# Vision transformer block on eight cores: the early hops issued from ScalarE's queue, the last image's transposed scores in two pairs of banks, and new orders

## What was changed

The hops of the first four images move from SyncE's list to ScalarE's, and VectorE packs shift 1, which is hopped, ahead of shift 0, which isn't. For the last image (pair 7, m = 1) the transposed scores of units 1 and 3 are written to the banks of the plain scores, with a semaphore of their own, and unit 2 waits for the exponential of unit 0. The constants' load goes behind the first pixels. All five lists are ordered anew; the first run of zero products goes from 45 to 35. The diff, cut to its core:

```diff
-        score_t_done = sem("score_t_done")
+        score_t_done, beside_done = sem("score_t_done"), sem("beside_done")
...
+        def last_image(n, m):
+
+            return n == PAIRS - 1 and m == 1
+
+        def banks_of(n, m, u):
+
+            return SA if last_image(n, m) and u % 2 else ST
...
-            def hop_early(n, m):
-
-                if n == 0 and m == 0:
-                    sp.wait_ge(half_set, 1)
-                for s in range(1, SHIFTS):
-                    sp.wait_ge(early_packed[n][m][s], 1)
-                    sp.dma_start(x_pack[n % 2][ROWS * s:ROWS * (s + 1), m, 0:steps(s), :],
-                                 stage_of(m, s)[:, 0:steps(s), :]).then_inc(early_hop[n][m], 16)
...
-            load_tokens(); load(0, 0); load(0, 1); load_embedding(); hop_early(0, 0); load_place(); hop_early(0, 1)
-            load(1, 0); load_qkv(); load(1, 1); hop_early(1, 0); load(2, 0); load(2, 1); hop_early(1, 1); load(3, 0)
...
+            load(0, 0); load(0, 1); load_embedding(); load_tokens(); load_place(); load(1, 0); load_qkv(); load(1, 1)
+            load(2, 0); load(2, 1); load(3, 0); load(3, 1); hop(2, 0); hop(2, 1); hop(2, 2); load(4, 0); load(4, 1)
+            hop(3, 0); hop(3, 1); hop(3, 2); load(5, 0); load_ffn(); load(5, 1); hop(4, 0); hop(4, 1); hop(4, 2)
...
-            inverse_deviation(0, 0, 0); pack_early(1, 0, 1); inverse_deviation(0, 0, 1); q_split(0, 0, 0)
-            k_split(0, 0, 0); q_split(0, 1, 0); pack_early(1, 1, 1); q_split(0, 0, 1); low_part_of_k(0, 0, 0)
...
+            inverse_deviation(0, 0, 0); inverse_deviation(0, 0, 1); pack_early(1, 0, 1); q_split(0, 0, 0)
+            k_split(0, 0, 0); q_split(0, 1, 0); low_part_of_k(0, 0, 0); k_split(0, 1, 0); pack_early(1, 1, 1)
...
-                act.wait_ge(score_t_done, 16 * n + 8 * m + 2 * u + 2)
+                if not last_image(n, m):
+                    act.wait_ge(score_t_done, 16 * n + 8 * m + 2 * u + 2)
+                elif u % 2:
+                    act.wait_ge(beside_done, u + 1)
+                else:
+                    act.wait_ge(score_t_done, 16 * n + 8 * m + u + 2)
...
-                nc.scalar.activation(probs[m][0:KEYS[kt], kt, 2 * jp:2 * jp + 2, :], both_banks(ST, KEYS[kt]), ACT.Exp,
+                nc.scalar.activation(probs[m][0:KEYS[kt], kt, 2 * jp:2 * jp + 2, :], both_banks(banks_of(n, m, u), KEYS[kt]), ACT.Exp,
...
+            def hop_early(n, m):
+
+                if n == 0 and m == 0:
+                    act.wait_ge(half_set, 1)
+                for s in range(1, SHIFTS):
+                    act.wait_ge(early_packed[n][m][s], 1)
+                    nc.scalar.dma_start(x_pack[n % 2][ROWS * s:ROWS * (s + 1), m, 0:steps(s), :],
+                                 stage_of(m, s)[:, 0:steps(s), :]).then_inc(early_hop[n][m], 16)
...
-            pack_early(0, 0, 2); pack_early(0, 1, 2); pack_early(1, 0, 2); keep_xhat(0, 0); keep_q(0, 0); keep_k(0, 0)
-            q_high(0, 0, 0); q_high(0, 1, 0); k_high(0, 0, 0); k_high(0, 1, 0); keep_xhat(0, 1); keep_q(0, 1)
...
-            exp(7, 0, 0); exp(7, 0, 1); keep_attn(6, 1); exp(7, 0, 2); exp(7, 0, 3); exp(7, 1, 0); copy_o(7, 0)
-            exp(7, 1, 1); exp(7, 1, 2); keep_xhat2(6); keep_attn(7, 0); exp(7, 1, 3); ffn_gelu(6); copy_o(7, 1)
-            keep_attn(7, 1); keep_xhat2(7, 0); ffn_gelu(7, 0); keep_xhat2(7, 1); ffn_gelu(7, 1)
...
+            pack_early(0, 0, 2); hop_early(0, 0); pack_early(0, 1, 2); hop_early(0, 1); pack_early(1, 0, 2)
+            keep_xhat(0, 0); keep_k(0, 0); keep_q(0, 0); k_high(0, 0, 0); q_high(0, 0, 0); q_high(0, 1, 0)
+            keep_xhat(0, 1); hop_early(1, 0); k_high(0, 1, 0); keep_q(0, 1); keep_k(0, 1); pack_early(1, 1, 2)
+            k_high(0, 0, 1); q_high(0, 0, 1); hop_early(1, 1); q_high(0, 1, 1); k_high(0, 1, 1); v_out(0)
...
+            copy_o(6, 1); exp(7, 0, 0); exp(7, 0, 1); keep_attn(6, 1); exp(7, 0, 2); exp(7, 0, 3); exp(7, 1, 0)
+            exp(7, 1, 1); copy_o(7, 0); exp(7, 1, 2); exp(7, 1, 3); keep_xhat2(6); keep_attn(7, 0); ffn_gelu(6)
+            copy_o(7, 1); keep_attn(7, 1); keep_xhat2(7, 0); ffn_gelu(7, 0); keep_xhat2(7, 1); ffn_gelu(7, 1)
...
-            pack_early(0, 0, 0); pack_early(0, 0, 1); pack_early(0, 1, 0); pack_early(0, 1, 1); prepare(); place(0, 0)
-            statistics(0, 0, 0); place(0, 1); normalise(0, 0, 0); pack_early(1, 0, 0); statistics(0, 0, 1)
-            spread_k(0, 0, 0); spread_q(0, 0, 0); spread_k(0, 1, 0); spread_q(0, 1, 0); normalise(0, 0, 1)
...
+            pack_early(0, 0, 1); pack_early(0, 0, 0); pack_early(0, 1, 1); pack_early(0, 1, 0); prepare(); place(0, 0)
+            statistics(0, 0, 0); normalise(0, 0, 0); place(0, 1); statistics(0, 0, 1); normalise(0, 0, 1)
+            spread_q(0, 0, 0); spread_k(0, 0, 0); spread_k(0, 1, 0); spread_q(0, 1, 0); pack_early(1, 0, 0)
...
-                upto(pe, exp_ready, unit)
+                if not last_image(n, m) or u == 0:
+                    upto(pe, exp_ready, unit)
+                elif u == 1:
+                    pe.wait_ge(max_ready, 4 * B)
+                else:
+                    pe.wait_ge(exp_ready, unit - 1)
+                pair = banks_of(n, m, u)
+                done = beside_done if last_image(n, m) and u % 2 else score_t_done
                 for g in range(G):
...
-                        mm(ST[0:rows, c], k_hi[n % NQ][r, m, g, t0:t0 + rows], q_hl[n % NQ][r, m, g, :],
+                        mm(pair[0:rows, c], k_hi[n % NQ][r, m, g, t0:t0 + rows], q_hl[n % NQ][r, m, g, :],
...
-                        last = mm(ST[0:rows, c], k_lo[n % NQ][r, m, g, t0:t0 + rows], q_max[m][r, g * W:(g + 1) * W],
+                        last = mm(pair[0:rows, c], k_lo[n % NQ][r, m, g, t0:t0 + rows], q_max[m][r, g * W:(g + 1) * W],
...
-                            last.then_inc(score_t_done, 1)
+                            last.then_inc(done, 1)
...
-            fill(45); embed(0, 0); embed(0, 1); fill(2); embed(0, 2); embed(0, 3); fill(4); turn_xhat(0, 0, 0)
-            fill(3); project_k(0, 0); project_q(0, 0); fill(9); turn_xhat(0, 0, 1); fill(3); scores(0, 0, 0)
...
-            project_out(6); scores_t(7, 0, 3); tail_fill(3); scores_t(7, 1, 0); weigh_v(7, 0, 0); weigh_v(7, 0, 1)
-            scores_t(7, 1, 1); q_fill(8, 1); turn_output(7, 0); q_fill(8, 1); scores_t(7, 1, 2); turn_back(7, 0)
-            turn_xhat(1, 6); q_fill(8, 1); scores_t(7, 1, 3); ffn1(6); weigh_v(7, 1, 0); weigh_v(7, 1, 1)
-            q_fill(8, 1); ffn2(6, 0); ffn2(6, 1); turn_output(7, 1); tail_fill(1); project_out(7, 0); turn_back(7, 1)
-            tail_fill(2); project_out(7, 1); q_fill(8, 3); tail_fill(5); turn_xhat(1, 7, 0); q_fill(8, 1); ffn1(7, 0)
-            turn_xhat(1, 7, 1); ffn2(7, 0); ffn1(7, 1); tail_fill(1); ffn2(7, 1)
...
+            fill(35); embed(0, 0); embed(0, 1); fill(4); embed(0, 2); embed(0, 3); turn_xhat(0, 0, 0); fill(2)
+            project_k(0, 0); project_q(0, 0); fill(5); turn_xhat(0, 0, 1); fill(6); project_k(0, 1); project_q(0, 1)
+            scores(0, 0, 0); project_v(0); fill(1); scores(0, 0, 1); fill(4); embed(1, 0); q_fill(1, 1)
...
+            project_out(6); scores_t(7, 0, 3); q_fill(8, 4); scores_t(7, 1, 0); weigh_v(7, 0, 0); scores_t(7, 1, 1)
+            weigh_v(7, 0, 1); scores_t(7, 1, 2); scores_t(7, 1, 3); turn_output(7, 0); q_fill(8, 1); turn_xhat(1, 6)
+            turn_back(7, 0); ffn1(6); weigh_v(7, 1, 0); weigh_v(7, 1, 1); q_fill(8, 1); ffn2(6, 0); ffn2(6, 1)
+            turn_output(7, 1); q_fill(8, 1); project_out(7, 0); turn_back(7, 1); tail_fill(2); project_out(7, 1)
+            q_fill(8, 6); tail_fill(3); turn_xhat(1, 7, 0); q_fill(8, 2); ffn1(7, 0); q_fill(8, 1); turn_xhat(1, 7, 1)
+            ffn2(7, 0); ffn1(7, 1); tail_fill(1); ffn2(7, 1)
 
```

More of the change, by code:

```diff
@@ L298, in store @@
                     sp.dma_start(tokens[t0:t0 + rows, :, :], src).then_inc(stored[par], 16)
-            load_tokens(); load(0, 0); load(0, 1); load_embedding(); hop_early(0, 0); load_place(); hop_early(0, 1)
-            load(1, 0); load_qkv(); load(1, 1); hop_early(1, 0); load(2, 0); load(2, 1); hop_early(1, 1); load(3, 0)
[L303 to L306, removed]
+            load(0, 0); load(0, 1); load_embedding(); load_tokens(); load_place(); load(1, 0); load_qkv(); load(1, 1)
+            load(2, 0); load(2, 1); load(3, 0); load(3, 1); hop(2, 0); hop(2, 1); hop(2, 2); load(4, 0); load(4, 1)
+            hop(3, 0); hop(3, 1); hop(3, 2); load(5, 0); load_ffn(); load(5, 1); hop(4, 0); hop(4, 1); hop(4, 2)
+            load(6, 0); hop(5, 0); load(6, 1); hop(5, 1); hop(5, 2); load(7, 0); load(7, 1); hop(6, 0); store(0)
+            hop(6, 1); hop(6, 2); hop(7, 0); store(1); store(2); hop(7, 1); hop(7, 2); store(4); store(3); store(5)
+            store(6); store(7, 0); store(7, 1)
             for p in range(2):
@@ L400, in _ @@
[L400 to L414, removed]
@@ L415, in _ @@
-            inverse_deviation(1, 5); normalise(1, 5); add_b2(6); inverse_deviation(1, 6); normalise(1, 6)
```

(134 more changed lines are left out.)

91 lines of the change are left out of this document (16 added, 75 removed).

## The program it belongs to

```python
h = concat([cls, patches @ W.T + b]) + pos            # 197 tokens of 128, patches of 3 x 14 x 14
n = layernorm(h)
Q, K, V = n @ q_proj + q_bias, n @ k_proj + k_bias, n @ v_proj + v_bias    # 8 heads of 16
P = softmax(Q @ K.T / 4)
h = h + (P @ V) @ out_w.T
f = gelu(layernorm(h) @ tril(W1).T + b1)
out = h + f @ tril(W2).T + b2
```

## The kernel as it stood

| what | value |
|---|---|
| time, median of 3 runs (lowest to highest) | 228.03 us (225.44 to 237.72) |
| the profiled execution's own time | 227.49 us |
| its span on the slowest core, core 2 | 225.7 us |
| spans of the 8 cores | 219.7 to 225.7 us |
| PE busy | 207.5 us (92%) |
| DVE / POOL / ACT busy | 154.6 / 137.6 / 134.0 us |
| hardware queue's packets, share of 16 DMA engines | 44.8% |

### One profiled run, no edit

One profiled execution on the slowest core, in us unless ns is written; L12 is line 12 of the kernel. 1 busy time (PEld: TensorE's weight loads), 2 busy tenths in 40 slices (PEclk: granted clock), 3 DMA queues, 4 the chain that ended last, 5 costly groups with the idle time before them and its releaser, 6 DMA issues.

```text
span 225.7 us, 5636 instructions; the slowest of 8 cores (219.7 to 225.7 us)
## 1 busy us (share of the span) xinstructions
PE 207.5 (92%) x2165; PEld 159.2 (71%) x2165; DVE 154.6 (69%) x400; ACT 134.0 (59%) x211; POOL 137.6 (61%) x145
## 2 busy tenths in 40 slices
...
GB/s 93 108 161 150 110 119 132 117 161 105 75 168 137 119 100 50 101 153 128 85 138 98 86 34 51 37 39 0 3 36 3 3 1 4 0 74 0 4 36 36
...
## 3 DMA queue, kind: packets, MB, share of 16 engines
q1 hardware_dynamic: 16738, 16.89, 44.8%
...
## 4 chain that ended last, share of the span: by engine, by line
PE 39%; POOL 20%; DMA 16%; SPq 9%; issue 7%; ACT 4%; DVE 4%; POOLq 0%; DVEq 0%; ACTq 0%
DMA pixels<-in_x 12%; POOL x_stage L322 9%; PE pv L870 7%; PE st L848 5%; PE ln L753 4%; SPq L247 4%; DMA pixels_beside<-in_x 4%; SPq L277 3%; PE ffn L923 3%; PE ffn L905 2%; PE sa L818 2%; PE st L853 2%; PE qkv L934 2%; PE pv L883 2%; POOL x_tok L347 2%
## 5 line engine op out<-in xcount | busy, mean ns | idle before, releaser
L612 DVE TENSOR_REDUCE row_max<-sa 100x4 fp32r<-100x788 f32 (+1 forms) x64 | 62.4, 975 | 23.3 <-PE sa L818 22.8
L484 ACT ACTIVATE probs<-st 100x792 f32<-100x792 f32 (+1 forms) x64 | 53.2, 831 | 35.7 <-PE st L853 34.6
L753 PE MATMUL ln<-wtok_sb,x_pack 126*100 126x128 f32 x280 | 38.1, 291 | 4.6 <-DMA x_pack<-x_stage 4.6
L336 POOL TENSOR_TENSOR rstd<-var,neg_half 100x4 f32<-100x4 f32 (+1 forms) x19 | 17.5, 920 | 38.5 <-DVE var L574 38.2
L753 PEld LDWEIGHTS ln<-wtok_sb,x_pack 126*100 126x100 f32 x280 | 34.6, 179 | 6.8 <-DMA x_pack<-x_stage 4.0
L322 POOL COPY x_stage<-pixels 84x980 f32<-84x980 f32 (+1 forms) x18 | 31.5, 1770 | 7.5 <-DMA pixels<-in_x 4.8
L848 PE MATMUL st<-q_hl,k_hi 32*100 32x198 f32 (+1 forms) x256 | 33.7, 293 | 0.7 <-ACT probs L484 0.4
L848 PEld LDWEIGHTS st<-q_hl,k_hi 32*100 32x100 f32 (+1 forms) x256 | 21.1, 160 | 14.2 <-issue 7.7
L818 PE MATMUL sa<-k_hi,q_hl 32*100 32x198 f32 (+1 forms) x256 | 27.4, 291 | 1.3 <-POOL q_hl L372 0.6
L853 PE MATMUL st<-q_max,k_lo 32*100 32x198 f32 (+1 forms) x256 | 28.6, 252 | 0.0
L870 PE MATMUL pv<-probs,v 97*32 97x198 f32 (+1 forms) x512 | 25.3, 334 | 0.3 <-DVE q_max L622 0.2
...
## 6 DMA issues: line engine op xcount, KB each, us to landing
...
```

Of the source, the lines that this page charges most:

```text
L336: nc.gpsimd.tensor_tensor(rstd[i][:, at], var[i][:, at], neg_half[:, at], ALU.pow)\
L484: nc.scalar.activation(probs[m][0:KEYS[kt], kt, 2 * jp:2 * jp + 2, :], both_banks(ST, KEYS[kt]), ACT.Exp, scale=DK ** -0.5).then_inc(exp_r ...
L612: nc.vector.reduce_max(row_max[m][0:rows, qt, 64 * jp:64 * jp + 64].rearrange("p (j c) -> p j c", j=2)[:, :, DK:DK + G], both_banks(SA, ro ...
L753: last = mm(psum[0:rows, c:c + D], x_pack[n % 2][0:k, m, t, t0:t0 + rows], wtok_sb[0:k, t, :], start=t == 0, stop=t == STEPS - 1)
```

## On the chip

| what | before | after |
|---|---|---|
| time, median (lowest to highest) | 227.0 us (225.44 to 237.72), 4 runs | 233.51 us (231.91 to 233.99), 4 runs |
| spans of the 8 cores, profiled execution | 219.7 to 225.7 us | 225.4 to 231.6 us |
| mean granted clock of the cores, same execution | 0.974 to 0.998 | 0.934 to 0.970 |
| first embedding starts, over the cores | 14.9 to 15.4 us | 20.3 to 22.1 us |

What follows compares the result with a forecast made beforehand. The prediction took the wait for images in the first 57 us, DMA bytes binding from 31 us, and the tail's exponentials as limits: 4 + 1 - 0.5 = 4.5 us off 227.49, about 223 us, range 218.5 to 228 us.

Steps and rivals of the forecast that it cites:

- The loads of pair 1 are issued about 10 us sooner: Start of the kernel: with the hops on ScalarE, SyncE issues pair 1's pixels, before at 15.96 us, about 10 us sooner.
- The DMA engines are 0.77 busy before 31 us, so 4 us of idle DMA can be recovered: Before 31 us: DMA idle 0.23 of the time, some 7 us; 4 us of it counted as recovered.
- The share of 0.95 from 31 to 57 us: Waiting for images, 31 to 57 us: DMA engines 0.95 busy, so the bytes were taken to bind there.
- An earlier start moves the whole remainder forward: After the first 57 us: PE runs as full as before, so an earlier start shifts all the rest forward.
- The strongest way to the other side: Start: early loads delay first hops 2 to 3 us, new lists leave PE short; nothing won, 228 to 230 us.
- A time slower by over 2%: Whole kernel: the outcome slower, given a chance of 0.05, against 0.46 for faster and 0.49 for within 2%.
- Two pairs of banks are worth 1 us in the tail: Last image's exponentials: two pairs of banks shorten them some 2 us; PE's other work hides half, leaving 1 us.
- The new orders cost 0.5 us: Reordered engine lists: 0.5 us given back from the gain.
- The clock: Rival named with the experiments: the idle stretch costs time through the clock PE is granted afterwards; no chance given.

## Review

### Why the prediction was wrong

The kernel became slower, 233.5 us against 227.0 (ratio 1.029, interval 1.020 to 1.039), where 223 us was forecast. **The main cause:** with the early hops on ScalarE's list, SyncE issues the pixels of pair 1's first image and the q, k, v weights (450 + 192 KB) ahead of the hops of images 0 and 1; the first embedding waits for the hop of image 0. That hop then takes 10.2 us to land, against 4.6 us where those loads are held back, and the first embedding starts at 20.3 to 22.1 us instead of 14.9 to 15.4. The delay of 5 to 7 us goes through to the end: in the profiled executions the cores' spans went from 219.7-225.7 to 225.4-231.6 us. Moving the hops alone, in the kernel before, gave a ratio of 1.041 (there the DMA engines also stood half idle from 31 to 57 us); putting them alone back, in the kernel after, gave 0.996; leaving them on ScalarE's queue and only holding pair 1's loads until image 1 was packed gave 0.995, with the hop landing in 4.55 us.

Step by step:

- *The loads of pair 1 are issued about 10 us sooner.* Right for its first image: 5.12 us instead of 15.96. But ScalarE could start to pack that image only at 20.3 to 22.1 us over the cores, against 21.8 to 23.3 before, and 21.0 to 21.6 with the hops put back on SyncE's list and the loads late again.
- *The DMA engines are 0.77 busy before 31 us, so 4 us of idle DMA can be recovered.* This is the step that failed, sign and size. The busy share did rise, to 0.87 before 15 us and 0.98 from 15 to 31 us, but the rate did not: 119 and 124 GB/s, where 120 and 129 were moved at 0.77. The empty share of the engines was no spare rate here. What the sooner loads took, they took from the hops: 642 KB at 120 GB/s are an estimated 5.5 us, worked out from these rows (4.3 us at the 152 GB/s that the engines moved from 8 to 21 us, while the hops were under way), and the first embedding came 5 to 7 us later. The share of 0.95 from 31 to 57 us, by which the bytes were said to bind there, was that of the slowest core alone; the other seven had 0.78 to 0.85. The Trainium skill, "DMA: Bandwidth & Descriptors", section "Issuing engines are not separate DMA queues", says that DMAs of different issuing engines run on the same 16 engines and interleave. The trace agrees that a queue of its own does not take a transfer past the loads, with the hop's wait of 10.16 us on a queue of its own and 9.50 us behind the loads on SyncE's. The Trainium skill, "Perfetto Trace Analysis", section "Identifying the Most-Contended Engine", calls occupancy misleading for the 16 DMA engines, and the rows above bear it out: 0.77 to 0.98 in share, 129 to 124 in GB/s.
- *An earlier start moves the whole remainder forward.* The mechanism is right in the main, with the sign turned: on the slowest cores the embedding of pair 2 starts at 64.5 us, and at 55.9 us with the hops put back on SyncE's list, 8.6 us apart; the spans are 231.6 and 224.4 us, 7.2 us apart.
- *The strongest way to the other side: the early loads share the DMA engines with the first hops, which land 2 to 3 us later, and the new lists leave PE short; the time is 228 to 230 us.* Its first half is what happened, under-sized: 5 to 7 us. Its second half did not, as the loss is gone with the new lists kept. A time slower by over 2% had a chance of only 0.05, though the bytes ahead of the hops and the rate could both be read from the trace of the kernel before, and their quotient would have given about the size.
- *Two pairs of banks are worth 1 us in the tail.* About right: the last image's exponentials span 3.43 us from first start to last instead of 5.28, and from the first of them to the end of the span 0.7 us is won (21.2 to 20.5).
- *The new orders cost 0.5 us.* With the hops put back on SyncE's list all the rest of the change together has a ratio of 0.9959 (0.9924 to 0.9994), about 0.9 us won, tail included; forecast for the same was 0.5. The term is not measured by itself: the first embedding also starts some 1 us sooner there (13.9 to 14.7 us), as the hopped shift is packed first, so a small order cost may be hidden in the 0.9.

The clock was a rival. PE idled for 8.5 to 9.7 us before the first embedding; after that the granted clock was 0.50, the lower level of 1.2 GHz (slowest core, 20.9 to 24 us), and the embedding's 20 matmuls took up to 4.56 us instead of 2.40; the mean over the run fell from 0.974-0.998 to 0.934-0.970. But with 75 products of zeros instead of 35 in front, PE did not idle, the clock was 1.00 until 31 us, and the kernel took 234.2 us all the same. And cores at one and the same mean clock differ by the hops' place. Of the changed kernel:

```profile
core 3: 230.8 us, clock 0.941
core 4: 230.2 us, clock 0.941
```

Of the changed kernel with the hops put back on SyncE's list:

```profile
core 1: 223.1 us, clock 0.946
...
core 4: 221.3 us, clock 0.946
```

That is 7.1 to 9.5 us at nearly the same clock. In another execution of the changed kernel the cores at 0.940 and 0.941 took 228.5 to 230.1 us.

Nor is the lower clock between 31 and 77 us needed for the loss. In the kernel before with pair 1's first image and the weights loaded ahead of the hops, all on SyncE's queue, four cores kept the clock at 1.00 from 31 to 220 us and took 225.9 to 226.7 us; a core of the kernel before that kept it at 1.00 up to 205 us took 219.7. That is 6.2 to 7.0 us, with the first embedding 5.4 to 6.5 us later (the four also had a clock of 0.68 to 0.79 from 15 to 31 us, and DMA engines 0.52 to 0.54 busy there, against 0.82). What stays open is what the clock adds beside it in the changed kernel: its two cores with 1.00 from 57 to 77 us took 225.4 and 225.5 us, the six with 0.71 to 0.92 there took 228.0 to 231.6, and a core whose data are late may have the lower clock for that reason.
